# Layer-norm stages written out with eight buffers, and an attention stage that loads its tokens first and fetches its keys over four slots

## The chip, the cores and the metric

The kernel runs on one core of a Trainium2 chip. The core has four compute engines that this case speaks of: TensorE (matrix products and transposes, into PSUM), VectorE, ScalarE and GpSimd (called PE, DVE, ACT and POOL in the profile), and SyncE (SP), which here only issues transfers. Each engine runs its own program in order and waits for the others by semaphores. Transfers (DMAs) issued from SP, ScalarE or GpSimd run on the same sixteen DMA engines. The metric is the time of one execution on the device in microseconds.

## The reference

Eight sequences of 512 tokens with 128 features go through four layers. Each layer is an attention, with a feed-forward part ahead of it and one behind it, and each adds its result to the tokens X. Ahead of every attention the tokens are normalised. The two operations that the change touches are

```
def _layernorm(x, axis=-1, eps=1e-05):
    m = jnp.mean(x, axis=axis, keepdims=True)
    v = jnp.var(x, axis=axis, keepdims=True)
    return (x - m) / jnp.sqrt(v + eps)
```

and layer 0's attention: 16 heads of 8 features, a softmax over scores q k / sqrt(8) plus a learned bias that depends on query and key through their distance: Wr holds a vector of 8 for each distance clipped to -128 to 128, and the bias of a pair is q times the vector of their distance, plus br of that distance.

## The kernel before, in words

The program is a row of stages in the order of the list at line 4700. Each stage holds its own buffers and semaphores and ends with a barrier of all engines, so a stage begins only when the one ahead has ended, its transfers included. X lies in DRAM between stages.

**prep (line 111)** normalises all 4096 tokens ahead of three attentions: layer 0's (`p4`), layer 2's (`p6`) and layer 3's (`p5`). Here it is called without `affine` and without `route`, so that most of its lines are not used. It goes through eight tiles of 512 tokens (a tile is 128 partitions by 4 rows by 128 features) in a loop of four turns with two buffers `s`. SP loads a tile in four DMAs of 64 KB (line 93, through `load_tiles`), after the identity matrix. VectorE takes four `bn_stats` (line 234), four `bn_aggr` (237), adds epsilon (239); GpSimd raises the variance to the power -0.5 (204); VectorE then subtracts the mean and multiplies, four times (247). `link` (222) makes VectorE wait for its own last instruction. TensorE turns the tile with four transposes (320) into PSUM, ScalarE copies it out (352) and issues its store to XNT, the transposed tokens in DRAM (354). A buffer of tokens is free for the next load after the scalings.

**relative_attention (line 2993)** is layer 0's attention. For each of the 8 sequences ("batches") it has 16 slots: 4 groups of four heads by 4 query tiles of 128. Every engine's program is written out slot by slot, from n = -16 to 143, and in each turn n an engine does work for several slots at once: biases for slot n + 6, scores for slot n + 3, the shift by the maximum for n + 2 on GpSimd and ScalarE, the exponentials for n, the values for n - 1. In the text i is n modulo 16 and b the batch.

A slot's biases are a product of queries with the vectors of 256 distances (3338 to 3346). ScalarE copies them out of PSUM (3458), SP stores them to DRAM in PR (`store_biases`, 3193) and reads them back with a row pitch one shorter, so that each query's row is moved by one place (`load_biases`, 3202). VectorE corrects the columns at the edge (3564), adds biases and scores and takes the maximum in one pass (3573).

Beside this, each turn i of the batch ahead prepares the next batch: TensorE projects queries, keys and values (`misc`, 3410), ScalarE copies them (3488 to 3497), and GpSimd splits each float32 number into three bf16 parts (`split`, 3246) and lays the parts out in DRAM (`lay_out`, 3263, DMA at 3275) in the order in which TensorE wants them: queries `q` in turn 3, keys `lA`, `lB`, `rA`, `rB` in turns 7 to 9. `lA` takes four DMAs of 128 KB, `lB` two, `rA` four of 64 KB, `rB` two. SP brings them back into SBUF: the queries in turn 5 (`bring_queries`, 3170), all keys in turn 11 (`bring_keys`, 3177), after one semaphore pair `laid_k` has counted every key DMA. TensorE waits for all four key transfers at its first scores of a batch (3355).

SP's program begins with 12 constants (3138 to 3149), then eight stores that clear PR (3152, 3153), which wait for GpSimd's memset, and then the tokens of batch 0 (`load_x(0)`, 3204) and its residual. GpSimd begins with that memset (3226) and eight DMAs of zeros into the unused places of `lB` and `rB` (3241, 3242), whose landing it waits for. TensorE's first projection waits for all constants, for VectorE's prepared bias weights (`weights_ready`, 3555) and for the tokens.

Of the kernel before, what the change touches and what calls it, by code (L numbers as in the profile page):

```python
# [6 lines left out]
BF16 = mybir.dt.bfloat16  # L7
# [103 lines left out]
def prep(nc, name, W, src, xnt, xn=None, permuted=False, affine=None, route=None, eps=1e-5):  # L111


    with Stage(nc, name) as st:
        xt = st.sb("xt", [128, 2, TILES, D])
        stats = st.sb("stats", [128, 2, TILES, 6])
        mv = st.sb("mv", [128, 2, TILES, 2])
        vare = st.sb("vare", [128, 2, TILES])
        rstd = st.sb("rstd", [128, 2, TILES])
        half = st.sb("half", [128, TILES])  # L120
        y = st.sb("y", [128, 2, TILES, D])
        yT = st.sb("yT", [128, 2, T])
        ident = st.sb("ident", [128, 128])
        psY = [st.ps(f"psY{i}") for i in range(2)]
        if affine:
            gb = st.sb("gb", [128, 2, D])
            z = st.sb("z", [128, 2, TILES, D])
        kind = route and route["kind"]
        if route:
            E, R, G = route["experts"], route["rows"], route["parts"]  # L130
            wr = st.sb("wr", [128, R])
            rb = st.sb("rb", [128, R])
            AT = NB * TILES
            iota = st.sb("iota", [128, AT, E])
            psL = st.ps("psL")
            psG = [st.ps(f"psG{i}") for i in range(4)]
            lg = st.sb("lg", [128, AT, R])
            mx = st.sb("mx", [128, AT])
            ex = st.sb("ex", [128, AT, E])
            sm = st.sb("sm", [128, AT])  # L140
            ri = st.sb("ri", [128, AT])
            pr = st.sb("pr", [128, AT, E])
            v8 = st.sb("v8", [128, AT, 8])
            i8 = st.sb("i8", [128, AT, 8], U32)
            fi = st.sb("fi", [128, AT, 2])
            pick = st.sb("pick", [128, AT])
            m0 = st.sb("m0", [128, AT, E])
            m1 = st.sb("m1", [128, AT, E])
            gt = st.sb("gt", [128, AT, R])
            sg = st.sb("sg", [128, AT, 1])  # L150
            hi = st.sb("hi", [128, AT, R], BF16)
            res = st.sb("res", [128, AT, R])
            parts = st.sb("parts", [128, AT, G * R])
            gT = st.sb("gT", [G * R, NB, T])
# [4805 lines left out]
```

## Time and profile before

| | us |
|---|---|
| median of 3 runs (lowest, highest) | 4884.37 (4877.7, 4892.31) |
| the profiled execution: its own time, its span | 4885.34, 4883.3 |
| busy in the span: PE, DVE, ACT, POOL | 3326.2, 2630.9, 1789.5, 1932.4 |
| first DMA of the three prep stages | 303.15, 3244.73, 3991.59 |
| first DMA of the stages that follow them | 348.92, 3289.62, 4036.79 |
| relative attention's first and last scores on PE | 412.1, 1107.3 |

The span runs from the first to the last instruction; the profiled execution's own time is 2.0 us longer. Busy times add up over stages with different limits, so what an edit is worth is read from its own stage. Two groups of views are of use here: the timeline, which lists instructions in order of time with the idle time ahead of each and what ended it, and the windows, which give each engine's busy time, TensorE's granted clock (1.00 is full speed) and the DMA engines' share and rate in a stretch.

### The profile page before, as it was taken

To read this page: it belongs to the slowest core of one execution; us is meant where nothing else is said; L and a number is where in the kernel's file an instruction comes from. 1 tells how busy PE (TensorE), PEld (TensorE's weight loads), DVE (VectorE), ACT (ScalarE), POOL (GpSimd) and SP (SyncE) were. 2 spreads that over 40 slices of the span, in tenths; PEclk is the share of its full clock that TensorE was granted. 3 is DMA by queue.
4 is the path that set the end of the run, shared out by engine and by line. 5 is a ranking of instruction groups with operands and counts; after the bars stand their busy time and mean duration, and the time that the engine had idled before them with its cause. 6 is when DMAs were issued, how large, how long until landed. Compare 5 with 4: busy or idle time off the path is not lost. (4 is left out here: it accounts for less than half of the span.)

```text
span 4883.3 us, 77274 instructions
## 1 busy us (share of the span) xinstructions
PE 3326.2 (68%) x26270; PEld 2149.3 (44%) x26270; DVE 2630.9 (54%) x6667; ACT 1789.5 (37%) x3485; POOL 1932.4 (40%) x2130
## 2 busy tenths in 40 slices
PE   7915989997938753999984865355446644888655
PEld 4913666665825641343432654352245431222334
DVE  4525888885415663544442656343337424777661
ACT  1704766772622221544441213141023112566411
POOL 4855555553753443433321445440153331111114
PEclk9957999997968875999996977576567556999765
DMA  4537888883440041222213022330143332111234
GB/s 149 85 69 210 272 263 269 263 266 128 95 90 5 13 139 57 61 60 66 62 36 89 7 80 83 119 61 18 39 114 80 94 81 81 57 61 57 60 84 92
DMA packets 478911, 490.18 MB, mean 100 GB/s; under 512 B 48294, under 2 KB 436332, under 8 KB 476204
## 3 DMA queue, kind: packets, MB, share of 16 engines
q1 hardware_dynamic: 399980, 407.81, 27.6%
q0 software_dynamic: 75104, 71.31, 8.1%
q10 hardware_dynamic: 3456, 6.29, 0.3%
q8 instruction: 211, 3.46, 0.3%
q14 instruction: 160, 1.31, 0.1%
HBM read 304.13 MB, written 211.44 MB: 106 GB/s over the span
## 5 line engine op out<-in xcount | busy, mean ns | idle before, releaser
L3281 POOL TENSOR_TENSOR a_t<-a_t,a_mx 128x1024 f32<-128x1024 f32 x128 | 242.5, 1894 | 323.8 <-DVE a_mx L3573 323.5
L1704 DVE TENSOR_REDUCE a_mx<-a_psR 128x2 f32<-128x1024 f32 x256 | 300.9, 1218 | 97.9 <-PE a_psR L1543 86.6
L3573 DVE CUSTOM_DVE_ANT_0 a_t<-a_psR,a_pos 128x512 f32<-128x512 f32 x512 | 322.2, 683 | 43.2 <-PE a_psR L3362 32.9
L1635 ACT ACTIVATE a_pT<-a_psR 128x1024 f32<-128x1024 f32 x256 | 260.9, 1024 | 218.8 <-PE a_psR L1561 215.1
L3465 ACT ACTIVATE a_pT<-a_psR 128x1024 f32<-128x1024 f32 x256 | 254.2, 1023 | 141.1 <-PE a_psR L3389 140.8
L3389 PE MATMUL a_psR<-a_ident,a_t 128*128 128x128 f32 x2048 | 271.8, 283 | 43.8 <-DVE a_mx L3573 42.7
L3389 PEld LDWEIGHTS a_psR<-a_ident,a_t 128*128 128x128 f32 x2048 | 227.7, 144 | 94.8 <-DVE a_mx L3573 56.4
L4347 POOL DMA_INDIRECT X<-m_ys,m_xi x156 | 245.3, 1573 | 54.6 <-issue 45.3
L1230 DVE TENSOR_REDUCE a_mx<-a_psR 128x1 f32<-128x512 f32 (+1 forms) x256 | 147.4, 618 | 171.5 <-PE a_psR L1012 171.0
L938 POOL TENSOR_SCALAR_AFFINE_SELECT a_pT<-a_pT 128x256 f32<-128x256 f32 (+1 forms) x192 | 104.8, 546 | 339.1 <-ACT a_pT L1117 338.0
L1117 ACT ACTIVATE a_pT<-a_psR 128x384 f32<-128x384 f32 (+1 forms) x384 | 181.1, 524 | 113.2 <-PE a_psR L1032 97.6
L1055 PE MATMUL a_psO<-a_pT,a_va 128*64 128x512 f32 (+3 forms) x1024 | 187.2, 467 | 0.5 <-ACT a_oU L1124 0.5
L2012 PE MATMUL a_psS<-a_prB,a_ident 128*128 128x256 f32 x512 | 141.2, 439 | 62.0 <-DVE a_prB L2171 62.0
L4429 PE MATMUL m_psG<-m_bT,m_wg 128*128 128x128 f32 x1248 | 171.8, 282 | 1.3 <-ACT m_bT L4479 0.7
L3564 DVE SCALAR_TENSOR_TENSOR a_pos<-a_later,a_rp,a_pos 128x128 f32<-128x128 f32 x384 | 134.1, 408 | 70.5 <-DMA a_pos<-PR 70.5
L3458 ACT COPY a_rp<-a_psR 128x512 f32<-128x512 f32 x256 | 137.7, 591 | 85.5 <-PE a_psR L3346 63.9
L4339 POOL DMA_INDIRECT XS<-m_rows,m_sloti x128 | 123.7, 966 | 103.8 <-DVE m_gt L4566 65.4
L1557 PE MATMUL a_psR<-a_qA,a_kA 32*128 32x512 bf16 x512 | 97.8, 386 | 88.1 <-ACT a_pT L1635 88.0
L4429 PEld LDWEIGHTS m_psG<-m_bT,m_wg 128*128 128x128 f32 x1248 | 155.5, 196 | 4.9 <-issue 3.9
L2671 POOL DMA_INDIRECT r_xg<-XW,r_idxi x64 | 63.1, 986 | 231.0 <-DVE r_idxi L2956 185.5
L320 PE MATMUL p_psY<-p_ident,p_y 128*128 128x128 f32 x96 | 26.8, 434 | 184.0 <-DVEq L259 184.0
L2012 PEld LDWEIGHTS a_psS<-a_prB,a_ident 128*128 128x128 f32 x512 | 112.6, 225 | 87.0 <-issue 38.0
(551 smaller groups left out, 9112.1 us busy)
## 6 DMA issues: line engine op xcount, KB each, us to landing
PR<-a_rp SPq DMA_DIRECT2D x128, 512.0 KB, 5.3
a_pos<-PR SPq DMA_DIRECT2D x64, 768.0 KB, 6.5
a_pos<-PR SPq DMA_DIRECT2D x64, 512.0 KB, 5.7
a_spreadi<-INV SPq DMA_DIRECT2D x32, 512.0 KB, 8.3
XS<-in_XS_fill_dram SPq DMA_DIRECT2D x6, 2574.0 KB, 12.7
m_xs<-XS SPq DMA_DIRECT2D x24, 528.0 KB, 5.3
r_wgu<-in_L_wgu_dram SPq DMA_DIRECT2D x64, 192.0 KB, 2.5
XR<-in_XR_fill_dram SPq DMA_DIRECT2D x2, 5070.0 KB, 19.3
```

What stands on the lines that cost most here:

```text
L1055: ins = pe.matmul(psO[64 * e:64 * e + 64, 128 * j:T], va[:, s, j, h:h + DV], pT[:, buf, e, at[j]:at[j] + L], start=(j == 0), stop=(j == 3))
L1117: a_.activation(pT[:, n % PTB, e, 0:L], psR[x % RING][:, 0:L], ACT.Exp).then_inc(exp_done, 1)
L1230: ins = v.tensor_reduce(mx[:, P % 2, it, e:e + 1], psR[x % RING][:, 0:L], AX.X, ALU.max, negate=True)
L1635: a_.activation(pT[:, n % PTB, 2 * pair:2 * pair + 2], psR[x % RING][:], ACT.Exp).then_inc(exp_done, 1)
L1704: v.tensor_reduce(mx[:, u // 4 % 2, u % 4, 2 * pair:2 * pair + 2], psR[x % RING][:], AX.X, ALU.max, negate=True).then_inc(max_done, 1)
L2012: ins = pe.matmul(psS[u % 2][:, j * 256:(j + 1) * 256], ident[:], prB[:, u % 2, 2 * j:2 * j + 2, :, d * HEADS:(d + 1) * HEADS], start=(d = ...
L3281: pool.tensor_tensor(t[:, n % 4, 0:2], t[:, n % 4, 0:2], bc(mx[:, n % 4, 0:2], T), ALU.subtract).then_inc(shifted_p, 1)
L3389: ins = pe.transpose(ps[:, e, j * 128:(j + 1) * 128], t[:, n % 4, 2 * pair + e, j * 128:(j + 1) * 128], ident[:])
L3465: a_.activation(pT[:, n % PTB, 2 * pair:2 * pair + 2], psR[ring["T", n, pair] % RING][:], ACT.Exp, scale=-1.0 if pair else 1.0).then_inc(e ...
L3573: v.tensor_tensor_reduce(out=t[:, n % 4, g], in0=psR[ring["S", n, pair] % RING][:, e], in1=pos[:, it, g], scale=1.0, scalar=-3e38, op0=ALU ...
L4347: pool.indirect_dma_start(out=full, out_offset=bass.IndirectOffsetOnAxis(ap=xi[:, j:j + 1], axis=0), in_=ys[:, j], in_offset=None, compute ...
L4429: ins = pe.matmul(psH[j % 2][:, c * 128:(c + 1) * 128], wg[:, j % 4, c * 128:(c + 1) * 128], bT[:, j % 2], start=True, stop=True)
```

## The change

`prep` is taken out and `norm` put in at the three places. It has no loop: all is written out for eight tiles, each with buffers, a PSUM bank and a token semaphore of its own. SP loads each tile with one DMA of 256 KB and later stores the turned tiles; ScalarE loads the identity and copies. VectorE scales tile b - 1 between the statistics and the aggregate of tile b.

In `relative_attention`, SP's helper functions move to the top unchanged, apart from `bring_keys`, and `load_x(0)` becomes SP's first instruction. `bring_keys` fetches one of the four key arrays, in the turns 9, 10, 11 and 12; the first, `lA`, has a semaphore pair `laid_l` of its own, the others share `laid_k`. GpSimd's order of splits and lays changes.

```
-def prep(nc, name, W, src, xnt, xn=None, permuted=False, affine=None, route=None, eps=1e-5):
+def norm(nc, name, W, src, xnt, eps=1e-5):
+    with Stage(nc, name) as st:
+        xt = st.sb("xt", [128, NB, TILES, D])
...
+            def _(sp):
+                for b in range(NB):
+                    sp.dma_start(xt[:, b], src[b * T:(b + 1) * T].rearrange("(k p) d -> p k d", p=128)).then_inc(x_in[b], 16)
+                for b in range(NB):
+                    sp.wait_ge(copied, b + 1)
+                    sp.dma_start(xnt[:, b * T:(b + 1) * T], yT[:, b]).then_inc(stored, 16)
+                sp.wait_ge(stored, 16 * NB)
...
+                for b in range(NB):
+                    pool.wait_ge(var_done, b + 1)
+                    pool.tensor_tensor(rstd[:, b], vare[:, b], half[:], ALU.pow).then_inc(rstd_done, 1)
...
+                def scaled(b):
+                    v.wait_ge(rstd_done, b + 1)
+                    for k in range(TILES):
+                        ins = v.tensor_scalar(y[:, b, k], xt[:, b, k], mv[:, b, k, 0:1], rstd[:, b, k:k + 1],
+                                              ALU.subtract, ALU.mult)
+                    ins.then_inc(y_done, 1)
+
+                for b in range(NB):
+                    v.wait_ge(x_in[b], 16)
+                    for k in range(TILES):
+                        ins = v.bn_stats(stats[:, b, k], xt[:, b, k])
+                    ins.then_inc(stats_done, 1)
+                    if b >= 1:
+                        scaled(b - 1)
+                    v.wait_ge(stats_done, b + 1)
+                    for k in range(TILES):
+                        ins = v.bn_aggr(mv[:, b, k], stats[:, b, k])
+                    ins.then_inc(mean_done, 1)
+                    v.wait_ge(mean_done, b + 1)
+                    v.tensor_scalar(vare[:, b], mv[:, b, :, 1], eps, None, ALU.add).then_inc(var_done, 1)
+                scaled(NB - 1)
...
+                a.dma_start(ident[:], W["ident"]).then_inc(ident_in, 16)
...
-        laid_k = [st.pool_dma_sem(64 + 192 * (NB // 2)) for s in range(2)]
+        laid_l = [st.pool_dma_sem(64 * (NB // 2)) for s in range(2)]
+        laid_k = [st.pool_dma_sem(64 + 128 * (NB // 2)) for s in range(2)]
...
+                def bring_keys(b, dst, key):
+                    s = b % 2
+                    if b >= 2:
+                        sp.wait_ge(scores_ready, 2 * SLOTS * (b - 1))
+                    if dst is lA:
+                        laid_l[s].wait(sp, 64 * (b // 2 + 1))
+                    else:
+                        laid_k[s].wait(sp, 64 + 128 * (b // 2 + 1))
+                    sp.dma_start(dst[:, s].rearrange("p m t -> p (m t)"), SPREAD[key][s]).then_inc(k_in[s], 16)
...
+                load_x(0)
                 def const(dst, src):
                     sp.dma_start(dst, src).then_inc(const_in, 16)
...
-                load_x(0)
                 load_residual(0)
...
-                    if i == 11 and 0 <= b + 1 < NB:
-                        bring_keys(b + 1)
+                    if 9 <= i <= 12 and 0 <= b + 1 < NB:
+                        bring_keys(b + 1, (lA, lB, rA, rB)[i - 9], ("lA", "lB", "rA", "rB")[i - 9])
...
                         if i == 3:
                             lay_out(b, "q", (0, 1, 2, 3))
+                            split(b, 1, 0, 2)
                         if i == 4:
-                            split(b, 1, 0, 2)
+                            split(b, 1, 2, 4)
                         if i == 5:
-                            split(b, 1, 2, 4)
+                            lay_out(b, "lA", (0, 1, 2, 3))
                         if i == 6:
                             split(b, 2, 0, 4)
                         if i == 7:
-                            lay_out(b, "lA", (0, 1, 2, 3))
-                        if i == 8:
                             lay_out(b, "lB", (0, 1))
                             lay_out(b, "rA", (0, 1))
-                        if i == 9:
+                        if i == 8:
                             lay_out(b, "rA", (2, 3))
                             lay_out(b, "rB", (0, 1))
```

## Rows read from the trace of the kernel before

**Rows 1.** Windows over the normalising stages: their sum, busy us of each engine (instructions).
```profile
sum 138.00, PE 26.75 PEld 17.15 DVE 60.88 ACT 14.04 POOL 24.93; mean PE 8.92 PEld 5.72 DVE 20.30 ACT 4.68 POOL 8.31
```

**Rows 2.** Timeline, first such stage: start us, us, engine line operation, [idle before].
```profile
303.15 0.35 SPq L180 DMA_DIRECT2D p_ident<-in_ident_dram  x1
...
307.31 0.87 DVE L234 BATCH_NORM_STATS2 p_stats<-p_xt 128x6 f32<-128x128 f32 x4 [55.69 <-DMA p_xt<-X]
308.33 0.38 DVE L237 BATCH_NORM_AGGREGATE p_mv<-p_stats 128x2 f32<-128x6 f32 x4
308.87 0.17 DVE L239 TENSOR_SCALAR p_vare<-p_mv 128x4 f32<-128x4 f32 x1 [0.16 <-DVE p_mv L237]
309.12 1.04 POOL L204 TENSOR_TENSOR p_rstd<-p_vare,p_half 128x4 f32<-128x4 f32 x1 [5.87 <-DVE p_vare L239]
310.20 1.12 DVE L247 TENSOR_SCALAR p_y<-p_xt,p_mv,p_rstd 128x128 f32<-128x128 f32 x4 [1.16 <-POOL p_rstd L204]
...
342.57 1.11 DVE L247 TENSOR_SCALAR p_y<-p_xt,p_mv,p_rstd 128x128 f32<-128x128 f32 x4 [1.12 <-POOL p_rstd L204]
```

**Rows 3.** Timeline of the second such stage, VectorE.
```profile
3248.88 0.87 DVE L234 BATCH_NORM_STATS2 p_stats<-p_xt 128x6 f32<-128x128 f32 x4 [18.65 <-DMA p_xt<-X]
...
3282.92 1.11 DVE L247 TENSOR_SCALAR p_y<-p_xt,p_mv,p_rstd 128x128 f32<-128x128 f32 x4 [1.12 <-POOL p_rstd L204]
```

**Rows 4.** 256 KB loads of X (line 1881), and the routing stage's timeline.
```profile
DMA to landing us min/median/max: 3.0/3.6/4.2
...
3721.20 1.67 POOL L2664 TENSOR_TENSOR r_rstd<-r_vare,r_half 128x8 f32<-128x8 f32 x1 [6.69 <-DVE r_vare L2854]
3721.46 1.65 DVE L2849 BATCH_NORM_STATS2 r_stats<-r_x 128x6 f32<-128x128 f32 x8 [0.41 <-DMA r_x<-X]
```

**Rows 5.** Timeline of relative attention's start.
```profile
362.13 1.02 DVE L3548 SCALAR_TENSOR_TENSOR a_wC<-a_wp,a_slots,a_wC 128x257 bf16<-128x257 bf16 x2
...
373.24 2.05 PE L3416 MATMUL a_psX<-a_xT,a_wq 128*128 128x512 f32 x2 [28.12 <-DMA a_xT<-XNT]
...
376.24 0.61 POOL L3256 CAST a_parts<-a_whole 128x512 bf16<-128x512 f32 x1 [13.23 <-ACT a_whole L3488]
```

**Rows 6.** Line 3242, half of GpSimd's zero lays.
```profile
L3242 POOL DMA_DIRECT2D SPREAD_rB<-a_parts x4: 666/666/719, 358.3 to 362.3; - x4
...
DMA to landing us min/median/max: 7.0/8.6/10.2
```

**Rows 7.** Timeline of the first key fetch and the first bias used.
```profile
404.40 0.33 SPq L3183 DMA_DIRECT2D a_lA<-SPREAD_lA  x1
...
414.97 1.14 DVE L3564 SCALAR_TENSOR_TENSOR a_pos<-a_later,a_rp,a_pos 128x128 f32<-128x128 f32 x4 [32.54 <-DMA a_pos<-PR]
```

**Rows 8.** The page's DMA issues: count, KB each, median us to landing.
```profile
PR<-a_rp SPq DMA_DIRECT2D x128, 512.0 KB, 5.3
...
a_pos<-PR SPq DMA_DIRECT2D x64, 512.0 KB, 5.7
```

**Rows 9.** Waits in relative attention: us in total, times, longest.
```profile
DVE a_pos L3564 <- DMA a_pos<-PR: 37.9, 26, 3.2
...
SPq L3183 <- DMA SPREAD_rB<-a_parts: 10.9, 1, 10.9
```

**Rows 10.** VectorE's timeline: one wait after key lays, one after the fetch.
```profile
479.84 1.14 DVE L3564 SCALAR_TENSOR_TENSOR a_pos<-a_later,a_rp,a_pos 128x128 f32<-128x128 f32 x4 [2.47 <-DMA a_pos<-PR]
...
590.57 1.14 DVE L3564 SCALAR_TENSOR_TENSOR a_pos<-a_later,a_rp,a_pos 128x128 f32<-128x128 f32 x4 [0.95 <-DMA a_pos<-PR]
```

**Rows 11.** SP's timeline: a bias store and the load behind it.
```profile
474.40 0.36 SPq L3193 DMA_DIRECT2D PR<-a_rp  x1
...
484.44 0.36 SPq L3202 DMA_DIRECT2D a_pos<-PR  x1
```

**Rows 12.** Windows with key lays and without; last TensorE's clock, DMA share, GB/s.
```profile
472.50:478.00 5.50, 5.18 (x98) 3.66 (x88) 3.81 (x10) 4.50 (x8) 5.42 (x7) 1.00 0.90 229
483.50:489.00 5.50, 5.05 (x74) 3.41 (x72) 2.34 (x6) 2.96 (x5) 0.67 (x1) 0.76 1.05 338
```

More of the change, by code:

```diff
@@ new lines, in norm @@
+        ident = st.sb("ident", [128, 128])
+        half = st.sb("half", [128, TILES])
+        xt = st.sb("xt", [128, NB, TILES, D])
+        y = st.sb("y", [128, NB, TILES, D])
+        yT = st.sb("yT", [128, NB, T])
+        stats = st.sb("stats", [128, NB, TILES, 6])
+        mv = st.sb("mv", [128, NB, TILES, 2])
+        vare = st.sb("vare", [128, NB, TILES])
+        rstd = st.sb("rstd", [128, NB, TILES])
+        psY = [st.ps(f"psY{b}") for b in range(NB)]
+        ident_in = st.sem("ident_in")
@@ L198, in _ @@
                 pool.wait_ge(half_set, 1)
-                with pool.Fori(0, NB // 2) as i:
-                    for s in range(2):
-                        b = i * 2 + s
-                        pool.wait_ge(var_done, b + 1)
-                        pool.tensor_tensor(rstd[:, s], vare[:, s], half[:], ALU.pow).then_inc(rstd_done, 1)
-                        if xn is not None:
-                            pool.wait_ge(y_done, b + 1)
-                            if affine:
-                                store_tiles(pool, xn, z[:, s], b, False, y_stored[s].sem)
-                            else:
-                                store_tiles(pool, xn, y[:, s], b, False, y_stored[s].sem)
@@ L211, in _ @@
-                if xn is not None:
-                    for s in range(2):
-                        y_stored[s].wait(pool, NB // 2 * 64)
+                for b in range(NB):
+                    pool.wait_ge(var_done, b + 1)
+                    pool.tensor_tensor(rstd[:, b], vare[:, b], half[:], ALU.pow).then_inc(rstd_done, 1)
             @block.vector
             def _(v):
-                v.sem_inc(x_free, 2)
-                v.wait_ge(const_in, 16 * NCONST)
-                STEPS = [0]
-                PER = 2 * (3 + (2 if affine else 0))
@@ L4677, in stage_L0_attn @@
 def stage_L0_attn(nc, W, X, S):
-    prep(nc, "p4", W, X, S["XNT"])
+    norm(nc, "p4", W, X, S["XNT"])
     relative_attention(nc, "a0", W, S["XNT"], X, S["PR"], S["SPREAD"])
@@ L4752, in program @@
         Stage.count = 0
-        Stage.pool_dma_count = [16] * 4
-        Stage.pool_dma = [ctx.enter_context(nc.semaphore(f"pool_dma{j}")) for j in range(4)]
+        Stage.pool_dma_count = [16] * 4 + [0] * 2
+        Stage.pool_dma = [ctx.enter_context(nc.semaphore(f"pool_dma{j}")) for j in range(6)]
         copy_in(nc, X, W["x"])
```

299 lines of the change are left out of this document (54 added, 245 removed).

## The prediction

> **What bounds the kernel now.** I read the page first: TensorE is busy 68% of the span, VectorE 54%, so no engine bounds the whole; each stage has its own limit. The page's chain of the work that ended last explains only a few per cent, so I went by stages. The windows over the three normalising stages come next [rows 1]: together 138 us, of which VectorE, the busiest engine, works 60.9. None is bound by an engine; each is a chain of waits. The timeline of the first [rows 2] shows the chain of one tile of 512 tokens: statistics 0.87, aggregate 0.38 from 0.15 later, variance plus epsilon ending at 309.04, GpSimd's power 1.04, and only 1.16 after 309.04 the four scalings (1.12). The next tile's statistics wait for those scalings. The last scaling (342.57) stands 32.37 us after the first (310.20), 4.62 per tile; the reader is to see that VectorE has nothing to do while GpSimd works. The second of the stages looks the same [rows 3]: 34.04 us from first statistics to last scaling, against 35.26 in the first.
>
> Relative attention follows the first of them. Its start is serial: TensorE's first projection waits 28 us for the tokens, GpSimd's split follows 3 us later, the keys are fetched at 404.40 and the first bias is used at 414.97 [rows 5, 7]. After that VectorE is nearly always busy; its waits on transfers come to 37.9 us in 26 places, all for biases that are stored to DRAM and read back skewed [rows 9]. By the VectorE timeline 7 of these follow GpSimd's query lays (9.6 us), 14 its key lays (23.5 us; the first is at 479.84), and only 5 the key fetch (4.8 us; the first is at 590.57) [rows 10]. "Lay" means a small GpSimd transfer that writes split queries or keys to DRAM.
>
> **The normalising stages.** The loop with two buffers becomes straight code with eight. Loads run ahead, so VectorE's order becomes statistics of tile b+1, scaling of b, aggregate and variance of b+1. The 1.16 that VectorE waited for the power now covers the next statistics (0.87). A tile costs 1.16 + 1.12 + 0.38 + 0.16 (aggregate's end to variance) + 0.17 + 0.05 for issue (my allowance) = 3.04. From first statistics to last scaling: 1.73 for the first tile's way to the variance, 7 x 3.04, and 1.16: 24.2 us. The first stage saves 35.26 - 24.2 = 11.1, the second 34.04 - 24.2 = 9.8, the third, which the windows show alike, 9.8: 30.7. Ahead of it the tokens are now the first DMA of SP, not after the identity, and one of 256 KB instead of four of 64 KB. First statistics came 4.16 after the stage's first DMA [rows 2]; a 256 KB load of X in an empty queue lands in 3.0 to 4.2, median 3.6 [rows 4]. That makes 3.7, 0.5 saved three times: 1.4. Transposes and copies trail VectorE as before, on engines idle between tiles; the store moves from ScalarE's queue to SP's, which has nothing left behind its eight loads. Sum -32.1.
>
> Does the power run as fast beside the statistics? In the routing stage it does a power of 128x8 in 1.67 from 3721.20, beside eight statistics that take 1.65 [rows 4], 0.21 each, as in rows 2. If nevertheless one held the other up in full, 7 x 0.87 x 3 = 18.3 us would be lost again and only 13.8 saved. On the other side, with no wait left VectorE's 20.3 per stage [rows 1] would stand: some 47 saved. I take 32.1, which has no step without a row but the 0.05.
>
> **The start of relative attention.** The first token load moves ahead of 12 constants and 8 clearing stores. TensorE then waits for VectorE's weights, done at 363.15 [rows 5]; one DMA ahead of the constants delays these by about 0.4. The projection starts at 363.7 instead of 373.24, 9.5 earlier. GpSimd cannot follow in full: it first waits for its own zero lays, the last issued at 362.3, with landings of 7.0 to 10.2 [rows 6], so 369.3 to 372.5. I take 371 against 376.24: 5.2 earlier (3.7 to 6.9), and the end of the laying moves with it (its order changes, its number does not). Call the key fetch's moment T. Before, the bias store of slot 0 left SP well ahead of T. Now the fetch of lB, which waits for all of lB, rA and rB, stands in front of it in SP's program, so the store leaves at T + 0.45, lands 5.3 later, and the skewed load lands 5.7 after that [rows 8]: T + 11.6 with the issue. Before it was 414.97 - 404.40 = 10.6 [rows 7]. The wait taken on costs 1.0; net -4.2, between -7 and +1.
>
> **The loop of relative attention.** Nothing is removed: 16 lays and 5 fetches per batch before and after. Moved are the lays (lA from slot 7 to 5; lB, rA, rB one slot earlier) and the key fetches (all at slot 11; now 9 to 12). TensorE needs keys at slot 13, and the last fetch leaves at the start of slot 12, over a slot ahead. While GpSimd lays, the DMA engines move 229 GB/s; in a stretch without lays 338 [rows 12]. A slot of some 5.5 us needs 0.52 MB stored and 0.66 loaded for biases. With lays (0.39 MB on average) 1.26 MB move and about 0.9 us of bias traffic is left over; without, 2.0 us are to spare. Then before: slots 7 to 9 pile up 2.7 us, slot 10 works 2.0 off, and the keys (1.57 MB, 4.7 us) lift it to 3.4 at slot 11. After: slot 5 has the lA lay (1.3) and the query fetch (1.6), 2.9; slot 6 with its token load ends at 1.7, slots 7 and 8 raise it to 3.1, slots 9 and 10 with half the keys each work off 0.4, and slot 12 ends near nothing. The peak is no lower where lays and stores meet, which is where VectorE stood still: the store issued at 474.40 was followed by its load only at 484.44 [rows 11]. So the 4.8 of the fetch class goes, and about as much comes up at slot 5: I take 0, and keep -28.3 (lay and fetch classes both gone) and +23.5 (the lay class twice) as ends.
>
> The Trainium skill ("DMA: Bandwidth & Descriptors", section "Queues, rings and completion order") says that every DMA engine takes turns between the queues that have work, packet by packet. By that rule a lay would cost the bias transfers its turns only, nothing would come up at slot 5, and the sum would be 4.8 lower. The rows show that the total falls as well, and I go by the rows.
>
> **Sum.** 4885.34 for the profiled execution (span 4883.3 and 2.0 around it), 1.0 above the median of the runs, 4884.37: -32.1 - 4.2 + 0 = 4849.0.
>
> **The rivals.**
> *A, the spreading works.* The lays no longer stand in three slots in a row, VectorE's lead suffices: 4849 - 28.3 = 4821. For it: only 2 of 16 slots per batch stall much. Against: the lays still stand beside bias stores, and the five waits after fetches average under 1 us.
> *B, the lA lay beside the query fetch.* The lay stalls double: 4849 + 23.5 = 4872. For it: the reckoning above, in which slots 5 to 10 all carry a backlog. The Trainium skill (same page, section "Why a DMA increments its semaphore by 16 and not by 1") says that a DMA is shared over as many engines as divide its patterns' slowest dimension. A lay's DRAM side has 4 there, so by that rule it would sit on four engines and make a store over sixteen wait for these. No row here shows the engines singly.
> *C, the power is held up by the statistics*: only 13.8 saved in place of 32.1, 4867. Against it stand rows 4.
> *D, slower: SP stands at slot 10.* Its new wait for all of lB, rA and rB has the bias store of slot 16 and load of slot 15 queued behind it, and VectorE waits for these. Before, SP waited for key lays once only, at the start, 10.9 us [rows 9]. If landings near 10.2 [rows 6] come a whole slot later than SP, 5.5 us go in each of seven batches, 38.5, and TensorE's clock, which read 0.76 on average of its two levels (1.2 and 2.4 GHz) after such a stall [rows 12], takes about 2 more each time, 14: 4849 + 52.5 = 4902. The gain is used up from 5.2 us per batch on. Against it: lays and wait both move by one slot, so the distance stays.
>
> **How the numbers follow.** Forecast 54% (4837 to 4861 of its own), A 18%, B 12%, C 10%, D 6%. The range 4822 to 4872 leaves out D and the outer part of A and B. A measurement of this kernel can tell about 0.3%, 14.7 us. Forecast, A, C and a sixth of B lie more than that below 4884.4: faster 0.84. The rest of B is within it, 0.10; D is slower, 0.06.
>
> **What would show it.** Scalings of successive tiles 3.0 us apart and normalising stages some 10.7 shorter (4.6 apart would be C or worse); the first projection near 363.7, the split near 371, the first bias about 4 earlier; VectorE's waits for biases again 30 to 45 us in total, some of them now after slot 5 (under 15 is A, over 55 is B); no wait of SP on the key lays after the first (otherwise D). The forecast is wrong if the first stage keeps over 40 us, or if the loop's batches change by more than 2 us each.

## The result and the profile after

The changed kernel takes 4816.99 us (median of 4 runs, 4810.28 to 4834.78) against 4884.34: a ratio of 0.9858, 95% interval 0.9838 to 0.9879. Its profiled execution took 4812.7 us with a span of 4811.1, 72.2 less than the span before. The direction was right. The size was not: the forecast was 36 us less, the medians lie 67 apart, and the time fell below the low end of the range. One of the four executions of the attention-alone kernel further down took 12800 us, for a reason that nothing on record shows, and the time given there is the median of the other three.

| stretch (stage to stage, or shift to shift) | before | after | difference | forecast |
|---|---|---|---|---|
| three normalising stages | 135.9 | 94.3 | -41.6 | -32.1 |
| relative attention: stage start to first shift | 69.7 | 63.4 | -6.3 | -4.2 |
| relative attention: first to last shift | 692.1 | 669.9 | -22.2 | 0 |
| all else | | | -2.1 | 0 |

"Shift" is VectorE's subtraction of the maximum, the last thing it does for a slot (line 3607 before, 3436 after); "gap k" below is the stretch from the shift of slot k of a batch to that of the next slot. GpSimd shifts two slots ahead, so what it lays in its turn 7 falls into VectorE's gap 9.

The windows over the three normalising stages answer [rows 1]: 138.0 us there, with slightly wider edges.

```profile
sum 94.27, PE 26.70 PEld 17.19 DVE 56.83 ACT 14.05 POOL 24.57; mean PE 8.90 PEld 5.73 DVE 18.94 ACT 4.68 POOL 8.19
```

The timeline of the first of them, after, stands against [rows 2] (start us, us, engine, line, operation, [idle before it]).

```profile
303.57 5.75 SPq L141 DMA_DIRECT2D p_xt<-X  x8
...
306.77 0.87 DVE L168 BATCH_NORM_STATS2 p_stats<-p_xt 128x6 f32<-128x128 f32 x4 [53.57 <-DMA p_xt<-X]
307.68 0.38 DVE L174 BATCH_NORM_AGGREGATE p_mv<-p_stats 128x2 f32<-128x6 f32 x4
308.09 0.17 DVE L177 TENSOR_SCALAR p_vare<-p_mv 128x4 f32<-128x4 f32 x1
308.17 0.86 DVE L168 BATCH_NORM_STATS2 p_stats<-p_xt 128x6 f32<-128x128 f32 x4
...
309.49 1.11 DVE L161 TENSOR_SCALAR p_y<-p_xt,p_mv,p_rstd 128x128 f32<-128x128 f32 x4 [0.46 <-POOL p_rstd L153]
310.53 0.37 DVE L174 BATCH_NORM_AGGREGATE p_mv<-p_stats 128x2 f32<-128x6 f32 x4
...
312.22 1.11 DVE L161 TENSOR_SCALAR p_y<-p_xt,p_mv,p_rstd 128x128 f32<-128x128 f32 x4 [0.35 <-POOL p_rstd L153]
...
328.59 1.11 DVE L161 TENSOR_SCALAR p_y<-p_xt,p_mv,p_rstd 128x128 f32<-128x128 f32 x4 [1.12 <-POOL p_rstd L153]
```

The reader is to see three things: scalings 2.73 apart (309.49, 312.22), a remaining wait for the power of 0.35 per tile, and gaps of only 0.04 and 0.03 ahead of the aggregate and the variance, where the kernel before had 0.15 and 0.16. The first statistics come 3.2 after the stage's first DMA, 4.16 before.

The start of relative attention, which began at 334.43, stands against [rows 5 and 7].

```profile
349.72 2.04 PE L3245 MATMUL a_psX<-a_xT,a_wq 128*128 128x512 f32 x2 [18.85 <-DVEq L3384]
...
357.48 0.61 POOL L3086 CAST a_parts<-a_whole 128x512 bf16<-128x512 f32 x1 [8.87 <-DMA SPREAD_rB<-a_parts]
...
393.17 1.14 DVE L3393 SCALAR_TENSOR_TENSOR a_pos<-a_later,a_rp,a_pos 128x128 f32<-128x128 f32 x4 [34.27 <-DMA a_pos<-PR]
...
397.80 1.00 DVE L3436 TENSOR_SCALAR a_t<-a_t,a_mx 128x512 f32<-128x512 f32 x1
...
1067.67 1.00 DVE L3436 TENSOR_SCALAR a_t<-a_t,a_mx 128x512 f32<-128x512 f32 x1
```

The last two rows are the first and the last shift. The same two of the kernel before:

```profile
418.58 1.00 DVE L3607 TENSOR_SCALAR a_t<-a_t,a_mx 128x512 f32<-128x512 f32 x1
...
1110.64 1.00 DVE L3607 TENSOR_SCALAR a_t<-a_t,a_mx 128x512 f32<-128x512 f32 x1
```

VectorE's waits for biases in the loop after (us in total, times, longest); [rows 9] had 37.9 in 26. The second row, from VectorE's timeline, is the first batch's wait in gap 9.

```profile
DVE a_pos L3393 <- DMA a_pos<-PR: 20.5, 24, 1.9
...
448.32 1.14 DVE L3393 SCALAR_TENSOR_TENSOR a_pos<-a_later,a_rp,a_pos 128x128 f32<-128x128 f32 x4 [1.52 <-DMA a_pos<-PR]
```

Sorted by the gap in which they stand, over all batches, the waits show what moved:

| VectorE's waits for biases, us (times) | before | after |
|---|---|---|
| gap 7, two gaps after the query lays | 9.6 (7) | 6.5 (7) |
| gap 9, after the change two gaps after the lay of `lA` | 0 | 6.1 (6) |
| gaps 11 to 13, after the last key lays | 23.5 (14) | 7.8 (11) |
| gaps 15 and 0, after the key fetch of turn 11 | 4.8 (5) | 0 |

SP's waits for key lays after, over the whole stage: one for `lA`, one for the others, both at the start, so that SP never stands at slot 10.

```profile
SPq L2991 <- DMA SPREAD_lA<-a_parts: 7.7, 1, 7.7
SPq L2991 <- DMA SPREAD_rB<-a_parts: 5.5, 1, 5.5
```

Where the loop's time came from is seen in the windows of gaps 8 to 12 of the first batch before (start:end, length, busy times, TensorE's clock, DMA share, GB/s). GpSimd lays `lA` from 467.87; its last key lay of the batch ends at 479.72.

```profile
461.37:467.21 5.84, 4.74 (x88) 3.57 (x84) 5.80 (x14) 3.74 (x6) 4.17 (x6) 1.00 1.01 338
467.21:471.74 4.53, 4.28 (x72) 2.98 (x68) 4.49 (x14) 3.49 (x5) 4.51 (x6) 1.00 0.55 143
471.74:476.36 4.62, 4.30 (x68) 3.01 (x68) 3.57 (x9) 4.00 (x7) 4.54 (x6) 1.00 0.82 191
476.36:483.45 7.09, 5.03 (x81) 3.96 (x80) 4.58 (x13) 3.90 (x6) 4.53 (x6) 0.95 0.95 267
483.45:491.22 7.77, 6.29 (x80) 4.61 (x79) 4.58 (x13) 3.75 (x5) 1.89 (x2) 0.72 1.03 326
```

And gaps 7 to 12 after; `lA` is laid from 435.54, the last key lay ends at 455.29.

```profile
434.76:439.96 5.20, 5.03 (x89) 3.82 (x92) 4.70 (x13) 3.97 (x7) 4.65 (x6) 1.00 1.01 330
439.96:445.80 5.84, 4.74 (x88) 3.57 (x84) 5.81 (x13) 3.74 (x6) 4.17 (x6) 1.00 0.99 298
445.80:451.94 6.14, 4.61 (x76) 3.07 (x72) 4.58 (x14) 3.74 (x6) 4.53 (x6) 1.00 1.02 314
451.94:456.46 4.52, 4.20 (x68) 2.90 (x60) 3.53 (x9) 3.89 (x6) 4.50 (x6) 1.00 0.92 254
456.46:461.25 4.79, 4.67 (x85) 3.70 (x85) 4.63 (x14) 3.67 (x6) 1.94 (x2) 1.00 0.97 275
461.25:467.01 5.76, 4.89 (x89) 3.73 (x92) 4.58 (x13) 3.93 (x7) 1.89 (x2) 1.00 1.03 360
```

Before, two gaps in a row move little (143 and 191 GB/s), and the two gaps behind them last 7.09 and 7.77 us while VectorE is busy 4.58 in each; TensorE's clock reads 0.95 and 0.72 there. After, no gap of the lays in this batch falls under 254, and gaps 11 and 12 last 4.79 and 5.76. The six middle batches agree in part: gap 9 moves 141 GB/s on average at a DMA share of 0.54 before, 252 at 0.86 after, but gap 10 moves 225 and 246, and the long gap is gap 12 alone, 7.31 us before and 5.59 after (gap 11: 5.72 and 5.31).

### The profile page after: what moved, and what is told of

It is laid out like the page before. It is cut to its first block and busy times, and to the rows that moved or that the text cites. A ratio compares the mean times of both kernels' runs of the same rounds, so it can differ in the third digit from the quotient of the medians.

```text
span 4811.1 us, 76403 instructions
## 1 busy us (share of the span) xinstructions
PE 3309.6 (69%) x26231; PEld 2140.6 (44%) x26270; DVE 2622.9 (55%) x6667; ACT 1789.5 (37%) x3485; POOL 1930.5 (40%) x2130
## 5 line engine op out<-in xcount | busy, mean ns | idle before, releaser
L4176 POOL DMA_INDIRECT X<-m_ys,m_xi x156 | 244.7, 1568 | 54.5 <-issue 43.9
L1838 PEld LDWEIGHTS a_psS<-a_prB,a_ident 128*128 128x128 f32 x512 | 112.2, 224 | 86.6 <-issue 37.9
L3810 ACT COPY m_wg<-m_wall 128x392 f32 (+1 forms) x156 | 88.7, 568 | 162.6 <-DVE m_ys L3988 66.0
## 6 DMA issues: line engine op xcount, KB each, us to landing
XS<-in_XS_fill_dram SPq DMA_DIRECT2D x6, 2574.0 KB, 12.8
```

Of the source, the lines that this page charges most:

```text
L1838: ins = pe.matmul(psS[u % 2][:, j * 256:(j + 1) * 256], ident[:], prB[:, u % 2, 2 * j:2 * j + 2, :, d * HEADS:(d + 1) * HEADS], start=(d = ...
L4176: pool.indirect_dma_start(out=full, out_offset=bass.IndirectOffsetOnAxis(ap=xi[:, j:j + 1], axis=0), in_=ys[:, j], in_offset=None, compute ...
```

## The experiments

First the two halves apart.

**The normalising stages alone** (the kernel before with `norm` at the three places).

```
-    prep(nc, "p4", W, X, S["XNT"])
+    norm(nc, "p4", W, X, S["XNT"])
```

> The new normalising stages with the old relative attention. If the parts add up, the three stages take 30.9, 31.2 and 32.2 us as in the changed kernel, 41.6 less than before, and attention keeps its old 69.7 us to the first shift by the maximum and about 692 us from the first to the last; time some 4843. Rival: the earlier end of the stage's transfers, or its clock, also helps the attention behind it; then the attention is over 10 us shorter than before and the time under 4832.

4845.5 us, ratio 0.9902 (0.9884 to 0.9920). The three stages take 94.6 in total, as in the changed kernel; the start stays at 70.7, the loop at 690.5 with 41.8 of bias waits.

**The attention alone** (the kernel before with the new `relative_attention`).

> The old normalising stages with the new relative attention. If the parts add up: 63.4 us to the first shift by the maximum (69.7 before), about 670 us from first to last shift (692 before), VectorE's waits for biases after the first about 20 us (38 before); time some 4856. Rival: the loop's gain was chance of one profiled execution; then its loop lies near 680 to 692 and the time at 4865 or more.

4860.5 us, ratio 0.9922 (0.9892 to 0.9952). The first stage takes 45.9, the start 64.6, the loop 671.7 with 20.6 of waits. By stretches the two runs together save 41.3 in the three stages, 5.0 in the start and 20.4 in the loop, 66.7 in all, where the changed kernel saves 70.1. The whole times, 46.5 and 31.6 less against 4892.0 on that chip, add up to 78.1 beside 67.4, so they agree only to some 11 us. The loop's gain comes again.

**Moved lays with a bunched fetch, spread fetch with the old lays.** In the changed kernel, one of the two edits of the loop put back each time.

```
-                    if 9 <= i <= 12 and 0 <= b + 1 < NB:
-                        bring_keys(b + 1, (lA, lB, rA, rB)[i - 9], ("lA", "lB", "rA", "rB")[i - 9])
+                    if i == 11 and 0 <= b + 1 < NB:
+                        for dst, key in ((lA, "lA"), (lB, "lB"), (rA, "rA"), (rB, "rB")):
+                            bring_keys(b + 1, dst, key)
```

> The changed kernel with all four key fetches back in turn 11, one behind another; the lays stay where the change put them. If the lays make the loop's gain: loop 668 to 675 us, VectorE's bias waits 18 to 25, time 4817 to 4823. If the spreading of the fetches makes it: loop 685 to 692, waits 33 to 40, time 4832 to 4839, with the waits behind turn 11.

4817.9 us, 0.9837 (0.9818 to 0.9855); loop 672.0, bias waits 27.1 in 26, two above what the theory of the lays had: 6.8 of them stand in gaps 15 and 0, behind the bunched fetch.

The other way round, GpSimd's old order (`lA` in turn 7, `lB` and half of `rA` in 8, the rest in 9), with the fetches spread:

> The changed kernel with GpSimd's splits and lays back in their old turns (lA in 7, the rest in 8 and 9); the key fetches stay in turns 9 to 12, so that the fetch of lB in turn 10 waits for lays of turn 9. If the lays made the gain: loop 690 us or more, with seven new waits of SP on the key lays; at 2 to 5 us each that reach VectorE the time is 4837 to 4870. If spreading the fetches made it: loop 668 to 678, time 4817 to 4825.

4843.3 us, 0.9899 (0.9881 to 0.9916); loop 694.0, bias waits 43.9 in 27. So the moved lays make the gain of the loop; the spread fetch alone makes none, and what it adds beside the moved lays (669.9 against 672.0) lies within what loops of kernels with the same lays differ by. The waits of SP in this run show what rival D described, where the lays do not move along with the fetch (us in total, times, longest):

```profile
SPq L27 <- DMA SPREAD_rB<-a_parts: 25.5, 6, 5.5
```

**Tokens late** (`load_x(0)` back behind the clearing stores, all else as changed).

> The changed kernel with one thing put back: SP's first token load stands again behind the constants and the clearing stores. Stage start to first shift by maximum took 69.7 us before, 63.4 after, and 69.3 where only the key lays stood in their old turns, so each part alone seems to hold all of the gain. Theory: the two parts stand in a chain and each gives 3 to 4.5 us: the split waits for the tokens again (27 us after the stage's start, not 23), the start takes 66.5 to 69, the kernel 4820 to 4823. Rival: the start is set by GpSimd's zero lays and by the order of the lays alone, and loading tokens first gives nothing: split at 23 to 24.5, start 62.5 to 64.5, kernel 4815 to 4818.

4820.0 us; start 68.0, the split 26.8 after the stage's start, released by ScalarE's copy of the projection and not by the zero lays. With old lays and early tokens (the run before) the start was 69.3. So the start's 6.3 needs both edits: tokens first bring the split forward, and the new order of the lays brings the keys forward. The fetch of `lB`, which stands on all key lays but those of `lA`, leaves 48.8 us after the stage's start in the changed kernel, 53.3 here and 54.5 in the run with the old lays (where the split came at 25.3, 2.3 later than in the changed kernel).

```profile
360.10 2.05 PE L3245 MATMUL a_psX<-a_xT,a_wq 128*128 128x512 f32 x2 [27.35 <-DMA a_xT<-XNT]
```

**VectorE's old order in the new stages.**

```
-                    if b >= 1:
-                        scaled(b - 1)
                     v.wait_ge(stats_done, b + 1)
...
+                    scaled(b)
-                scaled(NB - 1)
```

> The changed kernel with VectorE's order in the normalising stages put back (statistics, aggregate, variance, wait for the power, scaling of the same tile), but still written out, with eight buffers and loads of 256 KB. Theory: the gain of 41.6 us over three stages is made mostly by the order, which hides the power behind the next statistics and leaves no instruction waiting for its own engine: a tile costs 0.87+0.15+0.38+0.16+0.17+1.16+1.12 = 4.0 us in place of 2.73, a stage 39 to 41 us in place of 31.3, the kernel 4840 to 4848. Rival: the loop, its two buffers and its four loads per tile were the cost, and the order gives little: a stage 31 to 34, the kernel 4817 to 4826.

4827.8 us; the stages take 36.9, 37.4 and 38.2, in sum 112.5. Neither theory had it: the gain of 41.6 is 23.4 from writing the stage out (135.9 to 112.5) and 18.2 from the order (112.5 to 94.3). The expected 4.0 per tile was 3.63, because my two gaps of 0.15 and 0.16 are gone in this order as well. The loop's form had a third gap, 0.34 to 0.90 us from a tile's last scaling to the next tile's statistics, 11.7 us in 21 times over the three stages, where VectorE waits for its own scaling and goes through the loop's instructions. For tokens it waited only three times, at each stage's first tile, so the smaller loads and the two buffers held VectorE up nowhere else. VectorE's timeline of one tile:

```profile
309.65 0.86 DVE L168 BATCH_NORM_STATS2 p_stats<-p_xt 128x6 f32<-128x128 f32 x4
310.55 0.38 DVE L172 BATCH_NORM_AGGREGATE p_mv<-p_stats 128x2 f32<-128x6 f32 x4
310.96 0.17 DVE L175 TENSOR_SCALAR p_vare<-p_mv 128x4 f32<-128x4 f32 x1
312.25 1.11 DVE L161 TENSOR_SCALAR p_y<-p_xt,p_mv,p_rstd 128x128 f32<-128x128 f32 x4 [1.12 <-POOL p_rstd L153]
```

The aggregate still waits for the statistics by a semaphore, but starts 0.04 behind their end. What the loop's form had beside that wait was a count against a register and an instruction that raised a second counter (`link`); which of them took the other 0.11 was not tried.

Then why moved lays help.

**Three lay turns in a row, a turn earlier** (turns 5 and 6 of GpSimd exchanged: key lays in 6, 7, 8).

```
                         if i == 5:
-                            lay_out(b, "lA", (0, 1, 2, 3))
+                            split(b, 2, 0, 4)
                         if i == 6:
-                            split(b, 2, 0, 4)
+                            lay_out(b, "lA", (0, 1, 2, 3))
```

> The changed kernel with GpSimd's turns 5 and 6 exchanged: the split of the right keys in turn 5, the lay of lA in turn 6, so that key lays stand in three turns in a row again (6, 7, 8), each a turn earlier than in the kernel before, and with the same bytes. Theory: what costs is the row of three, since each turn leaves more behind for the next: first to last shift 685 to 694 us (692 before, 670 after), VectorE's bias waits 33 to 43, kernel 4833 to 4842. Rival: what counts is that the lays end earlier or that lA's fetch no longer waits for its lay; then 668 to 676, waits 19 to 27, kernel 4814 to 4822.

4836.7 us, 0.9904 (0.9878 to 0.9930); loop 689.5, bias waits 34.5 in 20, the longest 7.1 (in the changed kernel 1.9). The row of turns takes the gain away, not how early the lays end or whether `lA` has time until its fetch. Nor does a low rate in the gap of `lA`'s lay: here that gap (8) moves 296 GB/s on average over the six middle batches, at a share of 0.92, and gaps 9 and 10 move 226 and 246. In the first batch the key lays take from 447.06 to 460.44, 13.4 us; before 11.9, in the changed kernel 19.8, for the same 1.18 MB.

```profile
DVE a_pos L3393 <- DMA a_pos<-PR: 34.5, 20, 7.1
```

**No two lay turns in a row** (the last lays in turn 9, fetches in 9, 11, 12).

> The changed kernel with the last key lays (half of rA, rB) in turn 9 in place of 8, so that no two turns in a row hold key lays (5, 7, 9); lA is fetched in turn 9, lB and rA in 11, rB in 12. Same bytes. Theory that a row of lay turns costs: two in a row cost still, first to last shift falls to 660 to 667 us (670 after), bias waits to 10 to 17, kernel 4808 to 4814. Rival: with lA out of the row the rest is below VectorE's lead, or other traffic takes the place: 668 to 675, waits 18 to 27, kernel 4815 to 4822.

4809.6 us, 0.9864 (0.9823 to 0.9906); loop 663.4, waits 15.6 in 17. This looked like the first theory, but see the last runs: with the same lays the loop took 673.5 there.

**The lays spread finely**, 128 to 256 KB in each of seven turns in a row.

```
                         if i == 3:
-                            lay_out(b, "q", (0, 1, 2, 3))
+                            lay_out(b, "q", (0, 1))
                             split(b, 1, 0, 2)
                         if i == 4:
+                            lay_out(b, "q", (2, 3))
                             split(b, 1, 2, 4)
                         if i == 5:
-                            lay_out(b, "lA", (0, 1, 2, 3))
+                            lay_out(b, "lA", (0, 1))
+                            split(b, 2, 0, 4)
                         if i == 6:
-                            split(b, 2, 0, 4)
+                            lay_out(b, "lA", (2, 3))
                         if i == 7:
                             lay_out(b, "lB", (0, 1))
-                            lay_out(b, "rA", (0, 1))
                         if i == 8:
-                            lay_out(b, "rA", (2, 3))
+                            lay_out(b, "rA", (0, 1, 2, 3))
+                        if i == 9:
                             lay_out(b, "rB", (0, 1))
```

> The changed kernel with the same lays spread over seven turns in a row, 128 to 256 KB in each: queries in 3 and 4, lA in 5 and 6, lB in 7, rA in 8, rB in 9; the query fetch in turn 7, lA's fetch in 9, lB's and rA's in 11, rB's in 12. It tells apart why a row of lay turns costs. Theory of bytes: a turn has room for about a quarter of a megabyte beside the biases, and only what is over it piles up; then no turn piles up: first to last shift 655 to 665 us (663 with the lays in turns 5, 7 and 9, 670 in the changed kernel), bias waits under 14, kernel 4802 to 4814. Rival, the row itself: every lay DMA holds up the bias transfers issued beside it, whatever the bytes, and there is no empty turn to catch up: 680 to 695, waits over 30, kernel 4830 to 4842.

4812.3 us, 0.9827 (0.9797 to 0.9856); loop 666.3, a little above the theory of bytes and far from its rival, waits 12.8 in 12. It is not the row itself that costs, but how much falls together in it: any three turns in a row hold at most 768 KB here, where turns 7 to 9 of the kernel before held all 1152. The number of lays in three turns fell too, from 12 to 8, so bytes and number were not told apart.

```profile
DVE a_pos L3396 <- DMA a_pos<-PR: 12.8, 12, 1.7
```

**The query fetch away from the lay of lA, and beside it in the old order.** The changed kernel lays `lA` in the turn of the query fetch. The high rate in that gap let me think that the fetch fills time which a lay leaves idle.

```
-                    if i == 5 and 0 <= b + 1 < NB:
+                    if i == 7 and 0 <= b + 1 < NB:
                         bring_queries(b + 1)
```

> The changed kernel with one thing moved: the query fetch in SP's turn 7 in place of 5, so that lA's lay (turn 5) has no fetch beside it. Lays and bytes are the same. Theory that the fetch decides: a lay alone holds the bias transfers up and leaves the DMA engines half idle, and in the changed kernel the query fetch fills that time; without it the rate in the gap of lA's lay falls from 324 to under 250 GB/s, first to last shift goes to 678 to 690 us, bias waits to 28 to 40, kernel 4825 to 4838. Rival, the row of turns decides: 667 to 674 as in the changed kernel (670), waits 19 to 27, kernel 4814 to 4822.

4814.0 us, 0.9852 (0.9829 to 0.9874); loop 668.0, waits 20.8: no change, though the rate in gap 7 fell from 324 to 282 GB/s on average.

> The new normalising stages with the attention of the kernel before (key lays in turns 7, 8, 9, all keys fetched in turn 11), and its query fetch moved from turn 5 to turn 7, beside lA's lay. Without the move: first to last shift 690.5 us, bias waits 41.8, kernel 4845. Theory that the fetch decides: the DMA share in the gap of lA's lay rises from 0.54 to 0.85 or more and the loop falls to 670 to 684, waits 20 to 33, kernel 4825 to 4839. Rival, the row of three lay turns decides: the fetch only adds to the pile: 688 to 700, waits 38 to 50, kernel 4843 to 4855.

4856.4 us, 0.9939 (0.9920 to 0.9958); loop 703.2, waits 44.8 in 23. The fetch lifts the DMA share in gap 9 from 0.60 to 0.84 and the loop grows by 12.7 all the same. A fuller gap did not help: in the row of three the fetch makes it worse. Only 3.0 of the 12.7 are bias waits (41.8 to 44.8); TensorE's busy time in the loop grew by 8.8, at a granted clock of 0.95 in place of 0.97, and gaps 12 to 14, behind the stalls, by 11.4. The theory of the fetch fell in both runs. Gaps 9 to 12 of the first batch of this kernel:

```profile
452.22:456.74 4.52, 4.27 (x72) 2.97 (x68) 4.49 (x13) 3.48 (x5) 4.50 (x6) 1.00 0.82 250
456.74:461.37 4.63, 4.31 (x69) 3.02 (x68) 3.58 (x9) 4.01 (x7) 4.55 (x6) 1.00 0.83 187
461.37:468.58 7.21, 5.04 (x86) 3.82 (x89) 4.58 (x13) 3.97 (x7) 4.53 (x6) 0.99 0.93 259
468.58:476.70 8.12, 7.41 (x78) 5.60 (x72) 4.58 (x13) 3.67 (x5) 1.90 (x2) 0.50 1.01 314
```

Last, what the readings offered to improve.

**Scaling two tiles behind** (`scaled(b - 2)` between the statistics and the aggregate of tile b).

> The changed kernel, with VectorE scaling tile b - 2 (not b - 1) between the statistics and the aggregate of tile b, so that the power has a whole tile's time. Theory: the 0.35 us per tile that VectorE still waits, and 1.12 at the end, are only the power's way there and back; a tile costs 2.73 - 0.35 = 2.38, each stage 2.5 to 3.2 us less than 31.4, three of them 7.5 to 9.5, the kernel 4806 to 4811 beside 4817 to 4819 for the changed kernel. Rival: VectorE's instructions hold the power up, or TensorE, ScalarE and the stores behind the last scalings become the bound; the stages stay within 1 us of 31.4, the kernel 4815 to 4820.

4800.8 us, 0.9816 (0.9782 to 0.9851); the stages take 26.5, 27.0 and 27.8, in sum 81.3: 13.0 less, more than expected. A tile costs 2.28, with no wait left:

```profile
316.96 0.37 DVE L174 BATCH_NORM_AGGREGATE p_mv<-p_stats 128x2 f32<-128x6 f32 x4
317.36 0.17 DVE L177 TENSOR_SCALAR p_vare<-p_mv 128x4 f32<-128x4 f32 x1
317.44 0.86 DVE L168 BATCH_NORM_STATS2 p_stats<-p_xt 128x6 f32<-128x128 f32 x4
318.22 1.10 DVE L161 TENSOR_SCALAR p_y<-p_xt,p_mv,p_rstd 128x128 f32<-128x128 f32 x4
319.24 0.37 DVE L174 BATCH_NORM_AGGREGATE p_mv<-p_stats 128x2 f32<-128x6 f32 x4
```

**The wait for the zero lays later.**

```
-                for s in range(2):
-                    laid_k[s].wait(pool, 64)
...
                     if last == 4:
+                        if w == 1 and b == 0:
+                            for s in range(2):
+                                laid_k[s].wait(pool, 64)
                         link(pool.tensor_copy(p2, r))
```

> The changed kernel, with GpSimd's wait for its own zero lays moved from ahead of the first split to ahead of the first instruction that writes over the zeros' source (in the split of the left keys). Theory: that wait (8.9 us, to 23.05 us after the stage's start) is what the start stands on: the split comes 4 to 5 us earlier, right behind TensorE's first projection, and the first shift 2 to 5 us earlier: start 58.5 to 61.5 in place of 63.4, kernel 4812 to 4815. Rival: the zero lays fill the queue, so that the query lays behind them land no earlier: start 62.5 to 64.5, kernel 4816 to 4819.

4808.0 us, 0.9821 (0.9792 to 0.9851); start 60.5, 2.9 earlier. The split comes 18.2 after the stage's start (335.02) in place of 23.05, so 4.9 won there become 2.9 at the first shift. Eight kernels with early tokens, `lA` laid in turn 5 and this wait in its old place (the changed one among them) took 63.4 to 65.3 for the start, the three with the wait moved 59.1 to 60.5, so the gain holds and 2.9 is its lower end. The median lies lower than 2.9 explains; that rest is not accounted for.

```profile
353.21 0.61 POOL L3084 CAST a_parts<-a_whole 128x512 bf16<-128x512 f32 x1 [4.01 <-ACT a_whole L3318]
```

**The three together**, with the lays apart, and then with the fine lays.

> The changed kernel with three edits of the runs before together: the scaling two tiles behind (three normalising stages 81.3 us in place of 94.3), the wait for the zero lays moved back (start 60.5 in place of 63.4), the last key lays in turn 9 (first to last shift 663 in place of 670). Theory: the three stand in different stretches of one path, so their gains add: 13 + 3 + 6.5 = 22.5, the kernel 4792 to 4799. Rival: part of each is spread between single runs (the first to last shift moves by 3 us between kernels with the same lays), and together they give 13 to 16: 4800 to 4806.

4799.2 us, 0.9808 (0.9790 to 0.9826); stages 82.0 in sum, start 59.1, but loop 673.5 with waits 24.9: the third of the gains did not come.

> The changed kernel with lays spread over seven turns (as in the run with 666 us from first to last shift), the scaling two tiles behind and the wait for the zero lays moved back. Theory: the fine spread is worth 3 to 6 us beside the changed kernel also here: first to last shift 663 to 668, bias waits 10 to 16, kernel 4788 to 4796. Rival: the spread between kernels with few lay stalls is as large as that: 669 to 674, 4796 to 4803.

4795.7 us, 0.9803 (0.9786 to 0.9819); start 60.0, loop 670.3 with waits 13.6. This is the fastest kernel found, some 1.97% under the kernel before, where the changed one is 1.42% under it. Its waits lie in the theory's range, its loop in the rival's. Eight kernels with the changed kernel's lays (its own among them) had loops of 667.8 to 673.3, two with the lays apart 663.4 and 673.5, two with fine lays 666.3 and 670.3: fine lays bring the waits to 12.8 and 13.6, from 20.2 to 27.1 in the eight, but that the loop gains from it, or from lays apart, is not shown. Five with three lay turns in a row, the kernel before among them, lay between 689.5 and 703.2.

## Why the prediction was wrong in size

**The loop of relative attention: the step that failed.** The forecast gave it 0; it lost 22.2. Two of its parts came: the 4.8 of waits behind the key fetch went, and about as much (6.1) came up behind the lay of `lA` in turn 5. The part that failed is that the waits behind the other key lays would stay because the peak of the backlog is no lower (3.4 before, 3.1 after). Those in gaps 11 to 13 went from 23.5 to 7.8. The step was the sum of backlogs: one price, 0.9 us left over, for each turn with lays, and 2.0 to spare in each without, so that lays moved from three turns in a row to turns with others beside them gave the same peak. Both figures came from one window each [rows 12]. The window for "with lays" began at 472.5 and so missed the gap before it, 467.21 to 471.74, where `lA` is laid at 143 GB/s. Its 229 GB/s is no price of every lay turn: the gaps of the lays move 141, 225 and 263 GB/s before, on average over the six middle batches, and 324, 252 and 246 after (gaps 7, 9 and 10). So the turn of `lA`'s lay and the query fetch, where the sum let 2.9 us pile up, moves 324 where the sum reckoned with 229.

What took the place of that sum is the row: with the same bytes in each turn, the empty turn taken out brings the loop back to 689.5, and with lays of at most 256 KB per turn it does not matter that there is no empty turn (666.3). A higher rate in a single gap is not what helps, by the run with lay turns 6 to 8 (296 GB/s, 689.5) and the one with the query fetch in turn 7. That VectorE's lead covers what is left over is argued, not shown. The forecast had this as rival A, for 28.3; the loop lost 22.2, of which the bias waits are 17.4 (37.9 to 20.5), and the other 4.8 are not traced to one wait; TensorE's busy time in the loop fell by 4.2, with the granted clock at 0.98 in place of 0.97. By the prediction's own sign the waits, 20.5, lie between rival A's (under 15) and the forecast's (30 to 45). My argument against A, that the lays still stand beside bias stores, was true, as the 6.1 in gap 9 show, and weighed little.

Rival B, that the `lA` lay beside the query fetch doubles the stalls, did not come: taking the fetch away changed nothing. In the old row it costs, 12.7 us in the run that put it there. The Trainium skill ("DMA: Bandwidth & Descriptors", section "Why a DMA increments its semaphore by 16 and not by 1") has a DMA shared over as many engines as divide its slowest dimension, here four. A DMA share of 0.55 where `lA` is laid fits that, but the same lay has a share of 0.93 around it in the run with the query fetch moved away from it, and no run shows the engines singly. Why the gap of that lay runs so low in the kernel before, when it runs at 330 GB/s in the changed kernel, stays open. The Trainium skill (same page, section "Queues, rings and completion order") has the DMA engines take turns between queues, from which the prediction read a loop 4.8 shorter with nothing coming up at slot 5. The trace does not agree with that reading: 6.1 us came up behind that lay, and the loop lost 22.2.

**Rival D** did not come: SP waits once for `lA` and once for the others, at the start. The run with old lays shows its mechanism, 25.5 us in six waits, 4.3 each; even there little of it reached the loop, which took 694.0 against 690.5 and 692.1 with the old fetch.

**The normalising stages: mis-sized.** The mechanism was right, the size not: 41.6 came in place of 32.1. Of the 3.4 us missing in the first stage, 2.2 are the cycle (7 x 0.31): the sum kept the 0.16 from the aggregate's end to the variance, which was the loop's and is 0.03 now; it took the scalings at their full 1.12, where the aggregate starts 1.04 behind them; and the way to the power and back is 1.12, not 1.16 and 0.05. The rest is the first load (0.5), the first tile's way to its variance (0.2) and the end of the stage (0.5), which the sum had at nothing. Rival C did not come: the power takes 1.00 to 1.05 beside the statistics, as alone. The "some 47" that the prediction put on stages with no wait left comes to 44 from its own rows, and it is no bound: two tiles behind saved 54.6 (135.9 to 81.3), since VectorE's instructions overlap by 0.07 to 0.09 there and the stage's ends got shorter too.

**The start: one step short.** Forecast were the projection 14.8 and the split 22.1 after the stage's start; they came at 15.3 and 23.05, and the split was released by the zero lays, as argued. The first bias came 7.3 earlier, not 4.2, measured from the stage's start. The fetch of `lB` left 48.8 after the stage's start, 6.7 earlier than the first fetch before (55.5 [rows 7]), 2.4 more than the split, where I had moved the end of the laying by the split's gain alone; and from that fetch to the first bias it took 9.9, not 11.6, so that the wait taken on cost nothing beside the 10.6 of before. Of the 7.3, 1.0 is lost again before the first shift.

Put together: 9.5 for the normalising stages, 2.1 for the start, 22.2 for the loop and 2.5 elsewhere are the 36.3 between the forecast, 4849.0, and the profiled 4812.7.

## What to carry to other kernels

When small transfers run beside a steady store-and-load chain, spread their bytes over time, so that a stretch does not hold more than the DMA engines have to spare; here the same 1.18 MB per batch, laid within 12 to 13 us in place of some 20, cost the loop of eight batches some 20 us more. Spreading further cut the waits and showed no sure gain. Price such a stretch from all its repetitions and from its first moment on, not from one window. In a chain of small dependent instructions across two engines, write the order so that a whole tile of other work stands between a result and its use: one tile behind gave 18 us over three stages here, two behind 13 more.

## What the runs showed of the hardware

VectorE started an instruction that waits for its own last result 0.03 to 0.04 us after that result's end in the code written out, and 0.15 to 0.16 in the loop's form. An independent one started 0.07 to 0.09 before the last one's end. And a DMA share well under 1 did not mean that transfers were in time: in the old row of lays it is 0.55 in the first gap of the first batch, and VectorE waits for biases two and three gaps later. Nor was a higher share enough: in the row of turns 6 to 8 it is 0.92 in that gap, and the loop took 689.5.
